# First pass of a graph-attention kernel: the 128x1024 half-precision transpose moves from TensorE to a DMA, the normalisation from VectorE to ScalarE

### What is the reference?

```python
def reference(x, src, dst, ...):          # x is 10000 x 512, 2500 edges
    xn = _layernorm(x, axis=-1)
    # gnn: h = xn @ W; add h[src] * norm to rows dst, a self loop for every row
    # mix: q = softmax(xn @ W_in @ Wq, axis=-1) per head, k = softmax(xn @ W_in @ Wk, axis=-2)
    #      out = (q @ (k^T v)) @ W_out, over all 10000 rows, 8 heads of 64, 32 slices
    x = x + _L0_gnn_ref(xn, edge_index, ...) + _L0_mix_ref(xn[None], ...)[0]
    # ffn: layer norm, gate over 8 experts, top 2, hidden width 32, layer norm of the sum
    return x + _L0_ffn_ref(_layernorm(x, axis=-1)[None], ...)[0]
```

### Which lines change?

In the first pass, TensorE's eight 128x128 transposes, and ScalarE's copy of their result out of PSUM, are gone; one DMA on the SyncE queue transposes both halves from SBUF to SBUF into the same two-buffer tile, one tile ahead of the products. ScalarE computes the normalised rows and, from x again, their fp16 high half (scale and a shift that GpSimd makes); VectorE's normalisation is gone. The statistics run three tiles ahead instead of two, as far ahead as the load of x. The steps that find each edge tile's target row (one edge tile in every four tiles) leave VectorE's list in the first pass and join the one in the second pass. The five steps compute there what they did before.

```diff
-        xn = m.sb("a_xn", [P, D])
+        xn = (m.sb("a_xn", [P, D]), keep.g[:, 1, :])
         x16 = m.sb("a_x16", [P, R, 2, D], F16)
         xT = m.sb("a_xT", [P, R, 2, D], F16)
...
+                def transpose(t):
+                    b = t.slot(R)
+                    sp.wait_ge(x_lo_ok, t.n + 1)
+                    stand_alone(sp)
+                    if t.base >= R:
+                        sp.wait_ge(qk_ps, t.n + 1 - R)
+                    stand_alone(sp)
+                    sp.dma_start_transpose(xT[:, b].rearrange("p a (k n) -> p (a k) n", k=KD),
+                                           x16[:, b].rearrange("p a n -> p (a n)")).then_inc(xT_in[b], 16)
...
-                def load_targets(t):
-                    if t.base % X == 0:
-                        load_target_row(sp, t.uses(X), dst, dstrow, dstrow_in, t.base >= X, before_ok,
-                                        t.j is None and t.base // X == ETILES - 1)
-
-                over_tiles(sp, X, [(3, load), (1, load_targets), (1, store_halves), (0, store)])
+                over_tiles(sp, X, [(1, transpose), (3, load), (2, store_halves), (0, store)])
...
-                    nc.gpsimd.tensor_tensor(rs[:, t.slot(X):t.slot(X) + 1], var[:, b], keep.mhalf[:], ALU.pow
-                                            ).then_inc(rstd_ok, 1)
+                    q = t.slot(X)
+                    nc.gpsimd.tensor_tensor(rs[:, q:q + 1], var[:, b], keep.mhalf[:], ALU.pow).then_inc(rstd_ok, 1)
+                    pool.wait_ge(rstd_ok, t.n + 1)
+                    if t.base >= X:
+                        pool.wait_ge(x_hi_ok, t.n + 1 - X)
+                    stand_alone(pool)
+                    nc.gpsimd.tensor_scalar(shift[:, q:q + 1], mv[:, b, 0:1], rs[:, q:q + 1], -1.0, ALU.mult,
+                                            ALU.mult).then_inc(shift_ok, 1)
...
-                over_tiles(pool, X, [(-2, normalise_q), (2, rstd), (0, gather_dinv), (0, keep_dinv)])
+                over_tiles(pool, X, [(-2, normalise_q), (3, rstd), (0, gather_dinv), (0, keep_dinv)])
...
-                def norm(t):
-                    q = t.slot(X)
-                    dve.wait_ge(rstd_ok, t.n + 1)
-                    if t.base >= 1:
-                        dve.wait_ge(x_hi_ok, t.n)
-                        dve.wait_ge(x_lo_ok, t.n)
-                    nc.vector.tensor_scalar(xn[:], xb[:, q, :], mv[:, t.slot(R), 0:1], rs[:, q:q + 1],
-                                            ALU.subtract, ALU.mult).then_inc(xn_ok, 1)
-
...
-                        dve.wait_ge(var_ok, t.n + 1 - R)
-                        dve.wait_ge(xn_ok, t.n + 1 - R)
+                        dve.wait_ge(shift_ok, t.n + 1 - R)
...
                 def low_half(t):
+                    dve.wait_ge(xn_ok, t.n + 1)
                     dve.wait_ge(x_hi_ok, t.n + 1)
                     b = t.slot(R)
-                    nc.vector.tensor_tensor(x16[:, b, 1, :], xn[:], x16[:, b, 0, :], ALU.subtract
+                    nc.vector.tensor_tensor(x16[:, b, 1, :], xn[b][:], x16[:, b, 0, :], ALU.subtract
                                             ).then_inc(x_lo_ok, 1)
...
-                def find_earlier(t):
...
-                over_tiles(dve, X, [(1, norm), (-2, totals), (0, find_earlier), (-1, bias_q), (1, low_half),
-                                    (-2, reciprocals), (-1, bias_k), (0, distance_to_spare), (-1, row_max),
-                                    (2, statistics), (0, distance_if_before), (-1, less_max), (-1, column_max),
-                                    (0, target_or_spare), (2, aggregate), (0, self_loop), (0, keep_target),
-                                    (-3, low_q)])
+                over_tiles(dve, X, [(-1, bias_q), (-1, bias_k), (-1, row_max), (-1, less_max), (2, low_half),
+                                    (-2, totals), (-2, reciprocals), (-1, column_max), (0, self_loop),
+                                    (3, statistics), (3, aggregate), (-3, low_q)])
...
-                def high_half(t):
-                    b = t.slot(R)
-                    act.wait_ge(xn_ok, t.n + 1)
+                def halve(t):
+                    b, q = t.slot(R), t.slot(X)
+                    act.wait_ge(shift_ok, t.n + 1)
                     if t.base >= R:
-                        act.wait_ge(xT_ps, t.n + 1 - R)
+                        act.wait_ge(x_lo_ok, t.n + 1 - R)
+                    nc.scalar.activation(xn[b][:], xb[:, q, :], ACT.Identity, bias=shift[:, q:q + 1],
+                                         scale=rs[:, q:q + 1]).then_inc(xn_ok, 1)
+                    if t.base >= R:
+                        act.wait_ge(xT_in[b], 16 * t.uses(R))
                         act.wait_ge(x16_out[b], 16 * t.uses(R))
-                    nc.scalar.activation(x16[:, b, 0, :], xn[:], ACT.Copy).then_inc(x_hi_ok, 1)
-
-                def transposed(t):
-                    b = t.slot(R)
-                    act.wait_ge(xT_ps, t.n + 1)
-                    if t.base >= R:
-                        act.wait_ge(qk_ps, t.n + 1 - R)
-                    nc.scalar.activation(xT[:, b], ps_x[:, b], ACT.Copy).then_inc(xT_ok, 1)
+                    nc.scalar.activation(x16[:, b, 0, :], xb[:, q, :], ACT.Identity, bias=shift[:, q:q + 1],
+                                         scale=rs[:, q:q + 1]).then_inc(x_hi_ok, 1)
...
-                over_tiles(act, X, [(1, high_half), (-3, high_q), (0, h_rows), (1, transposed), (-1, exponent)])
+                over_tiles(act, X, [(2, halve), (-1, exponent), (0, h_rows), (-3, high_q)])
...
-                    pe.wait_ge(xT_ok, t.n + 1)
+                    pe.wait_ge(xT_in[b], 16 * (t.uses(R) + 1))
...
-                def transposes(t):
-                    b = t.slot(R)
-                    pe.wait_ge(x_lo_ok, t.n + 1)
-                    if t.base >= R:
-                        pe.wait_ge(xT_ok, t.n + 1 - R)
-                    for half in range(2):
-                        for k in range(KD):
-                            cols = slice(k * P, (k + 1) * P)
-                            last = nc.tensor.transpose(ps_x[:, b, half, cols], x16[:, b, half, cols], f.ident16[:])
-                    last.then_inc(xT_ps, 1)
...
-                over_tiles(pe, X, [(0, h_product), (-3, q_transposes), (1, transposes), (0, qk_product)])
+                over_tiles(pe, X, [(0, h_product), (-3, q_transposes), (0, qk_product)])
...
+                        if t.base >= K:
+                            sp.wait_ge(before_ok, etile(t))
+                            stand_alone(sp)
...
+                    pool.wait_ge(target_ok, j + 1)
...
+                def find_earlier(t):
+                    if not has_edges(t):
+                        return
+                    j = etile(t)
+                    if t.base >= K:
+                        dve.wait_ge(moved_ok, 3 * j)
+                    nc.vector.scalar_tensor_tensor(before[:], dstrow[:], keep.dstf[:, bass.ds(j, 1)],
+                                                   earlier[:], ALU.is_equal, ALU.mult, accum_out=prev[:]
+                                                   ).then_inc(before_ok, 1)
...
-                over_tiles(dve, X, [(3, less_max), (1, low_k), (2, same_target)])
...
+                dve.wait_ge(earlier_ok, 2)
+                over_tiles(dve, X, [(3, less_max), (1, low_k), (2, same_target), (2, find_earlier),
+                                    (1, distance_to_spare), (1, distance_if_before), (0, target_or_spare),
+                                    (0, keep_target)])
```

More of the change, by code:

```diff
@@ L218, in prepare @@
                                       "dinv_out", "spare_out"))
-        (filled, ident_ok, earlier_ok, iota_ok, pool_own, peaks_ok, peak_all_ok, deg_ok, dinv_ok, dve_own,
+        (filled, ident_ok, iota_ok, pool_own, peaks_ok, peak_all_ok, deg_ok, dinv_ok, dve_own,
          winT_ps, winT_ok, wqk_ps, wqk_ok, bcolB_ok, brow_ps, hot_ok, deg_ps, dinvT_ps, dinvT_ok,
@@ L222, in prepare @@
             m.sem("p_" + n) for n in (
-                "filled", "ident_ok", "earlier_ok", "iota_ok", "pool_own", "peaks_ok", "peak_all_ok", "deg_ok",
+                "filled", "ident_ok", "iota_ok", "pool_own", "peaks_ok", "peak_all_ok", "deg_ok",
                 "dinv_ok", "dve_own", "winT_ps", "winT_ok", "wqk_ps", "wqk_ok", "bcolB_ok", "brow_ps", "hot_ok",
@@ L231, in _ @@
                 own.do(nc.gpsimd.memset(keep.ident[:], 0.0))
-                own.do(nc.gpsimd.memset(keep.earlier[:], 1.0))
                 nc.gpsimd.memset(bd[:], 0.0).then_inc(filled, 1)
@@ L242, in _ @@
                                         channel_multiplier=1).then_inc(ident_ok, 1)
-                nc.gpsimd.affine_select(out=keep.earlier[:], in_=keep.earlier[:], compare_op=ALU.is_gt,
-                                        fill=0.0, base=0, pattern=[[-1, P]], channel_multiplier=1
-                                        ).then_inc(earlier_ok, 1)
                 own.do(nc.gpsimd.affine_select(out=f.ident16[:], in_=f.ident16[:], compare_op=ALU.not_equal,
```

(52 more changed lines are left out.)

### Where does the old version spend its time?

The page is one execution under the profiler, slowest core; times in us unless marked ns, Lnnn a source line. Parts: engine busy times, 40 slices in busy tenths (PEclk is TensorE's granted clock), DMA queues, the critical chain, the costliest instruction groups (busy, mean ns, idle before and its releaser), DMA issues. The chain is left out here.

```text
span 1135.6 us, 23910 instructions
## 1 busy us (share of the span) xinstructions
PE 1028.7 (91%) x6213; PEld 582.3 (51%) x6213; DVE 876.1 (77%) x2367; ACT 620.7 (55%) x1289; POOL 552.8 (49%) x983
## 2 busy tenths in 40 slices
PE   4199999999999999995999966899999999999983
PEld 3055555555555555552444433466666666666651
DVE  4579889898898988884445427458989988998987
ACT  2255444455454445543455523577777777777762
POOL 4033332333333333332444431368878887887893
PEclk9599999999999999997999988899999999999998
DMA  3245555555555555543988883213333333333112
GB/s 85 57 172 182 178 181 185 177 186 187 184 176 185 179 178 188 187 148 120 233 235 236 229 160 112 84 57 103 105 103 111 105 110 104 111 111 102 67 63 88
DMA packets 105451, 163.69 MB, mean 144 GB/s; under 512 B 23626, under 2 KB 28793, under 8 KB 105393
## 3 DMA queue, kind: packets, MB, share of 16 engines
q1 hardware_dynamic: 94704, 152.49, 41.8%
q0 software_dynamic: 5120, 10.50, 4.4%
q10 hardware_dynamic: 5568, 0.02, 0.3%
HBM read 75.41 MB, written 87.47 MB: 143 GB/s over the span
## 5 line engine op out<-in xcount | busy, mean ns | idle before, releaser
L747 PE MATMUL ap_h<-w_hi,a_xT 128*128 128x512 f16 x632 | 189.3, 381 | 1.1 <-ACT a_xT L712 1.1
L769 PE MATMUL ap_qk<-w_hi,a_xT 128*128 128x512 f16 x632 | 188.0, 379 | 0.0
L722 ACT ACTIVATE qT_hi<-ap_q 128x256 f32 (+1 forms) x79 | 30.3, 383 | 185.7 <-PE ap_q L781 185.7
L524 POOL TENSOR_TENSOR a_q<-a_q,a_total 128x256 f32<-128x256 f32 x79 | 48.4, 613 | 167.0 <-DVE a_total L625 167.0
L747 PE MATMUL ap_h<-w_lo,a_xT 128*128 128x512 f16 x316 | 120.4, 381 | 0.0
L769 PE MATMUL ap_qk<-w_lo,a_xT 128*128 128x512 f16 x316 | 119.8, 379 | 0.0
L1470 PE MATMUL cp_z<-k_logits 128*128 128x264 f16 x948 | 119.5, 276 | 0.0
L1501 PE MATMUL cp_o<-k_logits 128*128 128x512 f16 x474 | 115.2, 379 | 0.0
L1449 PE MATMUL cp_a<-k_logits,qT_hi 128*128 128x512 f16 x316 | 107.9, 385 | 7.2 <-PEq L1119 7.2
L1743 POOL TENSOR_TENSOR k_logits<-k_logits 128x512 f32<-128x512 f32 x79 | 108.4, 1373 | 1.6 <-ACT c_x L1590 1.5
L999 PE MATMUL bp_g<-b_x,b_k_hi 128*128 128x512 f16 (+1 forms) x316 | 95.9, 385 | 11.3 <-DVE b_k_lo L920 11.3
(11 more groups left out here) (264 smaller groups left out, 2509.0 us busy)
## 6 DMA issues: line engine op xcount, KB each, us to landing
a_x<-in_x SPq DMA_DIRECT2D x78, 256.0 KB, 2.8
x_table<-a_x SPq DMA_DIRECT2D x78, 256.0 KB, 3.0
h_table<-a_h SPq DMA_DIRECT2D x78, 256.0 KB, 2.1
y_table<-a_x SPq DMA_DIRECT2D x78, 256.0 KB, 2.0
b_x<-x_table SPq DMA_DIRECT2D x78, 256.0 KB, 3.9
c_y<-y_table SPq DMA_DIRECT2D x78, 256.0 KB, 2.7
out_x<-k_logits SPq DMA_DIRECT2D x78, 256.0 KB, 2.0
k_logits<-in_L_mix_W_in SPq DMA_DIRECT2D x2, 1024.0 KB, 7.0
```

What stands on the lines that cost most here:

```text
L747: last = nc.tensor.matmul(ps_h[:, b, :], xT[:, b, half, k * P:(k + 1) * P], ws[:, k, D:2 * D], start=(k == 0 and n == 0), stop=(k == KD - ...
L769: last = nc.tensor.matmul(ps_qk[:, b, :], xT[:, b, half, k * P:(k + 1) * P], ws[:, k, 0:D], start=(k == 0 and n == 0), stop=(k == KD - 1 a ...
```

### How long did it take before?

| | |
|---|---|
| time, median of 3 runs | 1136.36 us (1135.04 to 1137.82) |
| the profiled execution, its own time | 1137.46 us |
| its span | 1135.6 us |
| TensorE busy over the span | 1028.7 us (91%) |
| 200 to 400 us (first pass): TensorE, VectorE, ScalarE, GpSimd busy | 200.00, 179.38, 99.75, 66.37 us |
| the same stretch: granted clock, DMA share, rate | 1.00, 0.55, 183 GB/s |
| 580 to 680 us (second pass): TensorE, VectorE, ScalarE, GpSimd busy | 88.89, 40.70, 45.83, 41.77 us |
| the same stretch: granted clock, DMA share, rate | 0.96, 0.87, 214 GB/s |

### What happened to the run time?

The edit cost 6.3% of the run time.

The kernel after the change takes 1207.89 us, median of 4 runs (1205.18 to 1213.77), against 1137.09 us for the one before in 4 runs on the same chip: a ratio of 1.063, 95% interval 1.058 to 1.067. It is slower by 70.8 us. The profiled execution took 1206.99 us, its span is 1205.2 us.

What follows compares the result with a forecast made beforehand. The prediction took TensorE to bound the first pass: 5.85 to 5.40 us per tile saves at best 36 us over 79 tiles. It expected about half, some 18 us, hence 1118 us, range 1097 to 1190 us.

Steps and rivals of the forecast that it cites:

- What TensorE gains: First pass: without the eight transposes (0.45 us) a tile takes at best 5.40 instead of 5.85 us.
- Only DMAs as the danger: First pass: DMA may eat the gain, being busy for 4.0 of 5.4 us per tile with 256 KB more.
- the other engines have room: First pass: VectorE, busy for 5.25 us per tile, comes to 4.4 us.
- the transposing DMA landing too late: First pass: it must land within one tile, 5.4 us; plain transfers of its size land after 2.0 to 3.0 us.
- the chain of y's store, load and statistics: First pass: about 7 us of DMA plus VectorE's 4.4 us make 11.4 us for two tiles, 5.7 us each.
- The slower result that the prediction did name: First pass: transposing DMA two or three times a plain one, tile about 6.5 us, kernel about 1185 us; chance of slower 0.42.
- VectorE's relief: First pass: VectorE loses normalisation (0.54 us) and target steps (some 0.3 us), falling from 5.25 to 4.4 us per tile.
- The forecast of 1118 us: Whole kernel: likeliest case, about half of the possible gain, some 18 us; chance of faster by over 0.2% 0.53.
- the possible 36 us: First pass: the most that 79 tiles save if a tile takes 5.40 us instead of 5.85 us.
- The edge steps' move: Second pass: VectorE is busy for only 41% there, so the moved steps cost 0 to 4 us.

Runs made afterwards that it cites:

- the run with constant rows: Kernel after the change, but ScalarE's two passes over x take constant scale 1 and shift -0.5, waiting only for x's load: 1111.32 us, one run.

### Why was the prediction wrong?

**Main cause.** The kernel went from 1137 to 1208 us because the change put its new path of the normalisation into a ring of waits that turns once per tile: VectorE's statistics and aggregate, GpSimd's three small steps, ScalarE's two passes over x, VectorE's low half, self loop and next statistics. One turn takes 6.7 to 6.8 us, a tile took 5.86 us before, and with 6.69 us per tile the first pass takes 65.3 us more. Shown by three runs, of which the first two were timed once: with ScalarE's passes reading constants and waiting only for the load of x, in place of GpSimd's results (so this kernel leaves the normalisation out), and every list in the changed order, the kernel took 1111.3 us (5.52 us per tile); with the transposes put back on TensorE and the ring left, it took 1208.2 us (6.69 us per tile, the same as with the DMA); with the normalisation part alone undone (back on VectorE, one ScalarE pass, statistics two tiles ahead, the lists in their old order) and all work done, it took 1118.2 us (5.64 us per tile).

**What TensorE gains: right.** The prediction had TensorE as the bound before and 5.40 us as the best tile without its eight transposes. With the ring cut a tile took 5.52 us at 99% busy TensorE, and the granted clock from 200 to 400 us was 0.99 to 1.00 (1.00 is 2.4 GHz) in every run.

**Only DMAs as the danger: the step that failed.** The prediction judged the other engines by their busy sums ("the other engines have room"), put the waits between them at nothing, and named only loops through DMAs as what may eat the gain: the transposing DMA landing too late, and the chain of y's store, load and statistics, which it put at 5.7 us per tile. The runs showed a wait of 1.24 us of VectorE for ScalarE in each tile, and a tile of 6.69 us. The ring behind it was never drawn, though every link stood in the diff: the statistics at the end of VectorE's list for tile n+3, the low half of that tile in the middle of VectorE's next list, and between them GpSimd and 2 x 0.8 us of ScalarE. "Three tiles ahead" against a low half that is two tiles ahead is a distance of less than one list: 1.8 us of other VectorE work beside 3.07 us of GpSimd and ScalarE.

The slower result that the prediction did name, about 1185 us, was for a transposing DMA two or three times as dear as a plain one, landing after more than 6 us. A plain 256 KB transfer occupies the DMA engines for 0.75 us and the transposing one for 1.42 us, its issue takes about 1.3 us against 0.35 us, and it lands after 3.1 us. With the ring cut all of that fits under a 99% busy TensorE, and VectorE's statistics waited 0.2 us in 200 us for the load. It doesn't fit everywhere: put alone into the kernel before, at the head of its queue's list, the transposing DMA made it slower, 1149.1 against 1137.1 us. So the forecast of a slower kernel came near the measured 1207.9 us, which lies above even the end of its range (1190 us), by way of a cost that isn't the cause of this loss.

**VectorE's relief: wrong size.** The prediction let VectorE fall from 5.25 to 4.4 us per tile, since the normalisation (0.54 us) and the edge steps left its list. It fell to 5.21 us (155.66 us over 29.9 tiles). One part is the self loop, which took 1.10 us in place of 0.75 us, in the new order beside a GpSimd multiply over the queries (before, then after):

```profile
L681 DVE SCALAR_TENSOR_TENSOR a_x<-a_h,dinv,a_x 128x512 f32<-128x512 f32 x35 | 26.3, 751 | 19.0 <-ACT a_h L731 19.0
L628 DVE SCALAR_TENSOR_TENSOR a_x<-a_h,dinv,a_x 128x512 f32<-128x512 f32 x30 | 33.1, 1104 | 0.0
```

The self loop stands in the ring, so its 0.35 us may be a part of the longer turn; no run tried that alone. The other part is overlap. Before, the steps' own durations add up to about 1.0 us per tile more than the busy time, and after to only 0.6 us. In the kernel after, a step that needs nothing of its neighbour starts 0.09 us before that one ends, and one that needs its result starts 0.04 us behind its end:

```profile
300.22 0.48 DVE L583 SCALAR_TENSOR_TENSOR k_logits<-ap_qk,unscale,g 128x256 f32 x1
300.61 0.41 DVE L589 TENSOR_REDUCE a_top<-a_q 128x8 f32<-128x256 f32 x1
...
301.06 0.42 DVE L605 TENSOR_TENSOR a_q<-a_q,a_top 128x256 f32<-128x256 f32 x1
```

Three such pairs (maximum of a row and its subtraction, total and reciprocal, statistics and aggregate) stand side by side in the new order, where the old one put other steps between them. The rest of the lost overlap seems to have gone with the steps that left the list; no run split the two. With the normalisation back on VectorE and the old order, VectorE was busy for 5.06 us per tile, less than without it.

**The forecast of 1118 us** is what the change's other two parts give by themselves (1118.2 us), not this change, which adds a third part that was read as relief only. That the two agree so closely is luck: the prediction's own chain of 5.7 us per tile saves 0.15 us on 79 tiles, 12 us, which gives about 1125 us, and it put down half of the possible 36 us instead. The edge steps' move, put at a cost of 0 to 4 us in the second pass, cost nothing that shows there (143.2 us before, 138.5 us after, and 140.4 and 141.9 us in two kernels that kept them in the first pass) and gained in the first: with the transposing DMA, the old normalisation and the edge steps left there the kernel took 1149.1 us, 31 us more than with them moved.

**Open.** The part behind the second pass took 466.3 us in the kernel after and 460.2 us before, on the same instructions; in the other runs it lay between 461.4 and 467.6 us. It goes with the normalisation: 460.2 to 462.1 us in the four kernels that have it on VectorE, 464.9 to 467.6 us in the five that have it on ScalarE, each read from one execution. No run tells why.

### What carries over to other kernels?

When a step moves to another engine, draw the ring, not only the sums: write down in which engine's list, and where in it, each link of the chain stands, and count what other work lies between the step that starts the detour and the step that needs its end. "n tiles ahead" counts only as the difference between the two, here less than one list, and a detour longer than the work in between stops the in-order engine in every tile, however idle the other engines are. A wait charged to a DMA may be the last link of such a ring: look at when the DMA was issued and what that issue waited for before blaming its speed, and reorder only after checking which new ring the order closes; of the two reorderings here one closed a ring through the load of x (1222.7 us) and the other left ScalarE in one (1191.8 us).

### What did the runs show of the hardware?

- The transposing DMA, 128x1024 in fp16 from SBUF to SBUF, takes 1.24 to 1.31 us to issue on SyncE's queue, a plain one of 256 KB 0.33 to 0.38 us. The hardware queue's packets took 44.9% of 200 us with the transposes on TensorE and 66.1% with them on the DMA, both at 29.9 tiles: 3.00 us per tile for four plain transfers between SBUF and device memory and 1.42 us more for the transposing one. The Trainium skill, Advanced Engine Details and Errata, section X-Bar Transpose (TRN2), says that transposing DMAs are as fast as regular ones; here the transposing one occupied the DMA engines 1.9 times as long as a plain one of its size. The page DMA: Bandwidth & Descriptors of the Trainium skill, section Latency and other measured facts, gives 261 GB/s for a non-contiguous case; 256 KB in 1.42 us are 185 GB/s, an estimate from the two shares above.
- The self loop (two SBUF inputs, 128x512) took 1.10 us where GpSimd's multiply (0.69 us) had started 0.13 to 0.14 us ahead of it, and 0.75 us where the two ran apart, as in the run with statistics ahead of the self loop. Where the self loop had started first, by 0.23 to 0.24 us in the run with both lists reordered, it took 0.75 us and the multiply 0.98 us; where it had by 0.19 us in the run with constant rows, it took 1.37 to 1.38 us and the multiply 0.62 us. The Trainium skill, GPSIMD Engine Reference, section Specifications, says that GpSimd shares its SBUF interfaces with VectorE, with contention for VectorE instructions with two SBUF inputs; the durations agree with that, though no run isolated it. The multiply's 0.69 us against 0.61 us before has another cause: it took 0.69 us also where it ended 1.2 to 1.4 us ahead of the self loop.
- On VectorE most steps over 256 or 512 columns that need nothing of the one ahead of them start 0.07 to 0.09 us before that one ends. The subtraction behind its row maximum and the reciprocal behind its total start 0.04 us behind the end, the aggregate behind the statistics 0.13 to 0.19 us (kernel after, 300 to 341 us).
